# A two-layer graph network kernel: a shorter last chunk, normalization and store in four pieces, and frames made ahead of the first projection

### Which function is being tuned?

```python
# layer 0; layer 1 has the same shape: gather, weights per edge, frames, sum
h = relu(edge_feat @ W1 + b1)                    # [200000, 64]
w = (h @ W2 + b2).reshape(e, 4, 8, 8)            # four 8x8 matrices per edge
s_e, v_e = s[src], v[src]                        # gather of node rows
m0 = ALPHA * (einsum('ei,eio->eo', s_e * sh0, w_000)
              + C110 * einsum('eim,em,eio->eo', v_e, sh1, w_110))
m1 = ALPHA * (einsum('ei,em,eio->eom', s_e, sh1, w_011)
              + einsum('eim,eio->eom', v_e * sh0, w_101))
out = segment_sum(messages, dst, num_segments=n) + self_interaction

def _layernorm(x, axis=-1, eps=1e-05):
    m = jnp.mean(x, axis=axis, keepdims=True)
    v = jnp.var(x, axis=axis, keepdims=True)
    return (x - m) / jnp.sqrt(v + eps)
```

### What does the change do?

The last chunk has 12 tiles instead of 16: GpSimd gathers 12, TensorE makes the weights of 12, VectorE multiplies 12, and counts of the semaphores are filled up. The tiles left out hold padding alone. The normalization runs in four pieces of 25, 25, 24 and 24 blocks, interleaved; the squares go to ScalarE; each piece is stored by itself. Frames are made at the start of a round's first body rather than at its end. The column registers of the last two bodies and of the closing windows are all loaded ahead of the last round. The plan and the offsets are moved on at the start of a pass rather than at its end.

```diff
+PIECES = (slice(0, 25), slice(25, 50), slice(50, 74), slice(74, BLOCKS))
+LAST_TILES = -(-(N_EDGES - (CHUNKS - 1) * CHUNK) // GROUP) * GROUP_TILES
+LAST_HALVES = tuple(LAST_TILES // h for h in HALF_TILES)
...
-            sp.wait_ge(nodes_ready, 1)
-            sp.dma_start(x1.rearrange("(b p) f -> p b f", p=P), table[:, 0:BLOCKS, :]).then_inc(x1_stored, 16)
+            for a, piece in enumerate(PIECES):
+                sp.wait_ge(nodes_ready, a + 1)
+                sp.dma_start(x1.rearrange("(b p) f -> p b f", p=P)[:, piece, :], table[:, piece, :]
+                             ).then_inc(x1_stored, 16)
...
-                for t in range(TILES):
+                for t in range(tiles):
                     nc.gpsimd.indirect_dma_start(
...
+                if tiles < TILES:
+                    pool.inc_swdge_sem([s.rows_gathered[z]], [(TILES - tiles) * 16], mode="add")
...
+            def square_nodes(n, a):
+
+                act.wait_ge(centered, n * len(PIECES) + a + 1)
+                nc.scalar.activation(squared_nodes(PIECES[a]), table[:, PIECES[a], :], ACT.Square).then_inc(squared, 1)
...
+                    halves = LAST_HALVES[n] if last else H
...
-                        weigh(n, z1, r1, range(5, H))
+                        weigh(n, z1, r1, range(5, halves))
...
             def body0(...):
-                cols = load_columns(k)
+                if z == 0:
+                    make_frames(i, r, Steps(dve, frame_steps, (r - 1) * FRAME_STEPS))
                 if not tail:
                     projected = project(0, i + z, z1, r1, st)
...
-                if not tail:
+                if not last:
                     multiply(0, z1, r1, 3)
...
-                    sum_tiles(0, z1, r1, st)
+                    sum_tiles(0, z1, r1, st, LAST_TILES if last else TILES)
...
-                if z == 0:
-                    make_frames(i, r, Steps(dve, frame_steps, (r - 1) * FRAME_STEPS))
...
             def body1(...):
-                if not tail:
+                if not last:
                     multiply(1, z1, r1, 6)
...
-                if not tail:
+                if not last:
                     multiply(1, z1, r1, 7)
...
-                if not tail:
                     sum_tiles(1, z1, r1, st)
...
             def loop(n, count):
+                    dve.wait_ge(s.onehot_ready[1], r0)
+                    st.done(nc.vector.tensor_scalar(offs[:], offs[:], FEAT, None, ALU.add))
+                    st.need(st.done(nc.vector.tensor_scalar(plan[:, :, 0:TILES], ...)))
+                    dve.nop().then_inc(windows_moved, 1)
...
+                    cols = [load_columns(k) for k in range(CHUNKS - RING, CHUNKS + 1)]
-                    body(n, ROUNDS - 1, 0, r, st, True, False)
+                    body(n, ROUNDS - 1, 0, r, st, True, False, cols[0])
...
-                    body(n, ROUNDS - 1, 1, r, st, True, True)
-                    cols = load_columns(CHUNKS)
+                    body(n, ROUNDS - 1, 1, r, st, True, True, cols[1])
...
-                    dve.wait_ge(s.onehot_ready[1], r + 1)
-                    st.done(nc.vector.tensor_scalar(offs[:], offs[:], FEAT, None, ALU.add))
-                    st.done(nc.vector.tensor_scalar(plan[:, :, 0:TILES], plan[:, :, 0:TILES], float(P), None, ALU.add))
...
+            def center_nodes(a):      # reduce, mean, subtract of one piece
+            def add_squares(n, a):    # waits for ScalarE's squares, reduces them
+            def scale_nodes(n, a):    # waits for ScalarE's root, reciprocal, multiply
...
             def normalize(n):
+                last = len(PIECES) - 1
+                center_nodes(0)
+                for a in range(1, last + 1):
+                    center_nodes(a)
+                    add_squares(n, a - 1)
+                    if a > 1:
+                        scale_nodes(n, a - 2)
+                add_squares(n, last)
+                scale_nodes(n, last - 1)
+                scale_nodes(n, last)
```

More of the change, by code:

```diff
@@ L77, in need @@
         self.eng.wait_ge(self.sem, self.base + n)
-BODY_STEPS, PROLOGUE_STEPS, TAIL_STEPS = (8, 9), (5, 6), (10, 12)
+BODY_STEPS, PROLOGUE_STEPS, TAIL_STEPS = (8, 9), (7, 8), (8, 10)
 def build(nc, x, x_nodes, x_self, src, dst, dst_rows, sh, feat, rel, dist, identity, w1_0, b1_0, w2_0, si, w1_1, b1_1,
@@ L192, in build @@
         w2_scaled = sem("w2_scaled")
+        centered = sem("centered")
+        squared = sem("squared")
         var_ready = sem("var_ready")
@@ L332, in _ @@
             stream(0, count)
-            sp.wait_ge(nodes_ready, 1)
-            sp.dma_start(x1.rearrange("(b p) f -> p b f", p=P), table[:, 0:BLOCKS, :]).then_inc(x1_stored, 16)
+            for a, piece in enumerate(PIECES):
+                sp.wait_ge(nodes_ready, a + 1)
+                sp.dma_start(x1.rearrange("(b p) f -> p b f", p=P)[:, piece, :], table[:, piece, :]
+                             ).then_inc(x1_stored, 16)
             stream(1, count)
-            sp.wait_ge(nodes_ready, 2)
             whole = N_NODES // P
-            sp.dma_start(out[0:whole * P, :].rearrange("(b p) f -> p b f", p=P), table[:, 0:whole, :]
-                         ).then_inc(out_stored, 16)
+            for a, piece in enumerate(PIECES):
+                sp.wait_ge(nodes_ready, len(PIECES) + a + 1)
+                full = slice(piece.start, min(piece.stop, whole))
+                sp.dma_start(out[0:whole * P, :].rearrange("(b p) f -> p b f", p=P)[:, full, :], table[:, full, :]
+                             ).then_inc(out_stored, 16)
             sp.dma_start(out[whole * P:, :], table[0:N_NODES - whole * P, whole, :]).then_inc(out_stored, 16)
-            sp.wait_ge(out_stored, 32)
+            sp.wait_ge(out_stored, (len(PIECES) + 1) * 16)
         @block.gpsimd
@@ L353, in _, with gather @@
                                            bass.bass_isa.ReduceOp.max).then_inc(spans_known, 1)
-            def gather(n, z, r):
+            def gather(n, z, r, tiles=TILES):
                 s = layers[n]
@@ L380, in gather_all @@
                 with pool.Fori(0, count) as j:
-                    with pool.Fori(0, ROUNDS) as i:
+                    with pool.Fori(0, ROUNDS - 1) as i:
                         r = round_of(pool, j, i)
@@ L384, in gather_all @@
                             gather(n, z, r)
+                    r = round_of(pool, j, ROUNDS - 1)
+                    gather(n, 0, r)
+                    gather(n, 1, r, LAST_TILES)
                     reset_counts(n, round_of(pool, j, ROUNDS - 1))
@@ L390, in _ @@
             gather_all(0, count)
-            pool.wait_ge(x1_stored, 16)
+            pool.wait_ge(x1_stored, len(PIECES) * 16)
             gather_all(1, count)
@@ L580, in loop @@
                             hide(n, z, r0, half)
-                    act.wait_ge(windows_moved, (0 if n == 0 else count + 1) + j + 1)
+                    act.wait_ge(windows_moved, (0 if n == 0 else count) + j + 1)
                     copy_plan(n, 0, 0, r0, steps)
@@ L603, in loop, with squared_nodes, root_variances @@
                         body(ROUNDS - 1, z, r, True, steps)
-            def deviations(n):
-                act.wait_ge(var_ready, n + 1)
-                nc.scalar.activation(node_b[:], node_a[:], ACT.Sqrt, scale=1.0 / FEAT, bias=eps[:, 0:1]
-                                     ).then_inc(std_ready, 1)
+            def squared_nodes(piece):
+                return work[:, 0:BLOCKS * FEAT].rearrange("p (b f) -> p b f", f=FEAT)[:, piece, :]
+            def square_nodes(n, a):
+                act.wait_ge(centered, n * len(PIECES) + a + 1)
+                nc.scalar.activation(squared_nodes(PIECES[a]), table[:, PIECES[a], :], ACT.Square).then_inc(squared, 1)
+            def root_variances(n, a):
+                act.wait_ge(var_ready, n * len(PIECES) + a + 1)
+                nc.scalar.activation(node_b[:, PIECES[a]], node_a[:, PIECES[a]], ACT.Sqrt, scale=1.0 / FEAT,
+                                     bias=eps[:, 0:1]).then_inc(std_ready, 1)
+            def deviations(n):
+                square_nodes(n, 0)
+                for a in range(1, len(PIECES)):
+                    square_nodes(n, a)
+                    root_variances(n, a - 1)
+                root_variances(n, len(PIECES) - 1)
             square_lengths()
@@ L706, in loop @@
             def loop(n, count):
-                H = HALVES[n]
+                s, H = layers[n], HALVES[n]
                 def body(z, r, last):
@@ L712, in body @@
                         scatter(n, z, r)
+                        pe.sem_inc(s.weights_ready[z], H - LAST_HALVES[n])
                         return
+                    halves = LAST_HALVES[n] if last else H
                     if n == 0:
-                        weigh(n, z1, r1, range(2, H))
+                        weigh(n, z1, r1, range(2, halves))
                         sum_products(n, z1, r1, 0)
@@ L986, in multiply, with sum_tiles @@
                 ins.then_inc(s.weights_used[z], 1)
```

(63 more changed lines are left out.)

### Where does the old version spend its time?

The page is one execution under the profiler, slowest core; times in us unless marked ns, Lnnn a source line. Parts: engine busy times, 40 slices in busy tenths (PEclk is TensorE's granted clock), DMA queues, the critical chain, the costliest instruction groups (busy, mean ns, idle before and its releaser), DMA issues.

```text
span 4168.0 us, 76267 instructions
## 1 busy us (share of the span) xinstructions
PE 3391.4 (81%) x23178; PEld 1952.9 (47%) x23178; DVE 3469.6 (83%) x5246; ACT 2181.1 (52%) x6573; POOL 3004.4 (72%) x3143
## 2 busy tenths in 40 slices
PE   5777777777777777777459999999999999999995
PEld 3444444444444444444235555555555555555553
DVE  8888788888878888887759988888888888888887
ACT  3555555555555555555336655555555555555553
POOL 5777777777777777777277777777777777777772
PEclk7888888888888888888779999999999999999998
DMA  3111111111111111111212212122121212121212
GB/s 104 33 30 33 29 35 33 29 33 29 33 29 35 33 29 33 29 33 29 34 35 44 47 37 47 37 47 46 38 48 37 47 37 47 37 47 37 47 37 31
DMA packets 220966, 159.83 MB, mean 38 GB/s; under 512 B 125489, under 2 KB 194994, under 8 KB 220466
## 3 DMA queue, kind: packets, MB, share of 16 engines
q0 software_dynamic: 100352, 51.58, 8.6%
q1 hardware_dynamic: 84946, 90.16, 8.4%
q10 hardware_dynamic: 35650, 17.88, 1.6%
HBM read 148.94 MB, written 10.43 MB: 38 GB/s over the span
## 4 chain that ended last, share of the span: by engine, by line
POOL 42%; issue 25%; DVE 15%; PE 7%; DMA 7%; DVEq 2%; POOLq 0%; SPq 0%; ACT 0%; ACTq 0%
POOL rows L364 42%; PE red L687 4%; DVE prod L977 3%; DMA src<-in_src 3%; PE wps L674 2%; DMA rows<-in_x,src 2%; DMA rows<-x_rows,src 2%; DVE prod L983 1%; DVE q L1032 1%; DVEq L1060 1%; DVE q L1042 1%; DVE prod L970 1%; PE wps L667 1%; DVE table L1056 1%; DVE rest L998 0%
## 5 line engine op out<-in xcount | busy, mean ns | idle before, releaser
L364 POOL DMA_INDIRECT rows<-x_rows,src x1568 | 1509.8, 963 | 569.4 <-issue 564.9
L364 POOL DMA_INDIRECT rows<-in_x,src x1568 | 1493.8, 953 | 508.5 <-issue 494.6
L687 PE MATMUL red<-prod,ident 128*128 128x336 f32 (+1 forms) x4704 | 1492.2, 471 | 0.0
L687 PEld LDWEIGHTS red<-prod,ident 128*128 128x128 f32 x4704 | 883.0, 193 | 626.5 <-issue 180.9
L667 PE MATMUL wps<-bias_parts,ones 64*128 64x448 bf16 (+1 forms) x2352 | 479.8, 405 | 694.3 <-DVE prod L977 490.8
L983 DVE TENSOR_TENSOR prod<-wps,q 128x896 f32<-128x896 f32 x784 | 835.1, 1082 | 185.3 <-PE wps L674 168.2
L493 ACT ACTIVATE gap<-iota,slot_plan 128x128 bf16<-128x128 f32 x3136 | 935.6, 386 | 7.0
L674 PE MATMUL wps<-w_sb,hidden 64*128 64x448 f32 (+1 forms) x3920 | 753.6, 480 | 0.0
L511 ACT ACTIVATE sums<-red 128x336 f32<-128x336 f32 (+1 forms) x294 | 136.3, 464 | 1082.3 <-PE red L687 1081.7
L667 PEld LDWEIGHTS wps<-bias_parts,ones 64*128 64x128 bf16 x2352 | 115.3, 95 | 1230.7 <-DVE prod L977 607.2
L674 PE MATMUL wps<-w_oi,hidden 64*128 64x256 f32 (+1 forms) x2352 | 533.5, 579 | 0.0
(11 more groups left out here) (126 smaller groups left out, 3205.6 us busy)
## 6 DMA issues: line engine op xcount, KB each, us to landing
mlp<-in_dist SPq DMA_DIRECT2D x196, 256.0 KB
mlp<-in_feat SPq DMA_DIRECT2D x98, 256.0 KB
rows<-in_x,src POOLq DMA_INDIRECT x1568
rows<-x_rows,src POOLq DMA_INDIRECT x1568
frames<-frame ACTq DMA_DIRECT2D x49, 144.0 KB, 1.8
geo<-frames ACTq DMA_DIRECT2D x98, 72.0 KB
src<-in_src SPq DMA_DIRECT2D x196, 8.0 KB
geo<-in_sh ACTq DMA_DIRECT2D x98, 32.0 KB, 1.7
```

The source lines that it names most:

```text
L364: nc.gpsimd.indirect_dma_start(out=rows[z][:, t, :], out_offset=None, in_=table_rows, in_offset=bass.IndirectOffsetOnAxis(ap=src_sb[z][:, ...
L687: ins = nc.tensor.matmul(red[:, bank * 512:bank * 512 + cols], ident[:], pr[:, i, :, a:b, :], start=(i == 0), stop=(i == MUL - 1))
```

### What were the times without the change?

| | |
|---|---|
| median of 3 runs | 4162.87 us (4162.75 to 4166.69) |
| profiled execution, its own time | 4169.84 us |
| its span | 4168.0 us |
| granted TensorE clock, mean | 0.901 of full speed |
| PE busy | 3391.4 us (81%) |
| VectorE (DVE) busy | 3469.6 us (83%) |
| ScalarE (ACT) busy | 2181.1 us (52%) |
| GpSimd (POOL) busy | 3004.4 us (72%) |
| chain that ended last | POOL 42%, issue 25%, DVE 15%, PE 7%, DMA 7% |

### Faster or slower?

New time over old: 0.9951, so close to no change.

The changed kernel takes 4144.63 us (median, 4142.15 to 4146.56) against 4165.21 us (4162.75 to 4167.18) for the kernel before on the same chip (six executions of each; 4162.87 us was the median of the first three of the kernel before): a ratio of 0.9951, 95% interval 0.9938 to 0.9964, which is 20.6 us less (15 to 26 us). The profiled execution of it took 4144.45 us, its span is 4142.1 us. That of before took 4169.84 us, 4.6 us above its median, so the two spans differ by 25.9 us, more than the medians do. In the chain of work that ended last GpSimd has 61% where it had 42%, and VectorE 5% where it had 15%.

The account below looks back on a forecast made before the run. GpSimd's gathers, one every 1.25 us, were taken to bound both layers. Gains of 7.5 us (layer 0), 2.5 us (layer 1) and 17 us (normalization and stores) summed to 27 us, giving 4136 us, between 4127 and 4147.

Parts of the forecast that it names:

- moving the frames inside a round gains nothing in the steady state: Rounds of both layers: GpSimd issues a gather every 1.25 us and VectorE waits for rows, so moving frames gains nothing.
- the last full body of layer 0 starts about 3 us later than before: End of layer 0: rows come 5 us earlier, but frames (4 us) and three loads (2 us each) outlast the 6.76 us wait.
- 10.6 us had been summed: Behind layer 0's last full body leave: frames and a load 5.5 us, one multiply 1.8, half the 3.35 reduction, plan 1.6.
- layer 1 gives only 2.5 us: End of layer 1: the 3.44 us wait, 1.3 us of weights and 1.6 us of plan go; earlier loads cost 4 us.
- the term for the pieces: Normalization and store: VectorE needs 16 us instead of 18.7, the last store leaves 6 of 12; 8.5 us per layer, 17 together.
- The strongest way to a slower kernel: Layer 0 rounds: frames and unhidden loads cost 3 us beyond VectorE's spare 2 us, losing 50 us, about 4185 us; slower: 0.02.

### Why was the prediction right, and where its sum was off?

The prediction was 4136 us between 4127 and 4147 us, a gain of 27 us on 4163 us. The change measured 4144.63 us, 20.6 us less than before, so direction and range held and the gain was three quarters of the forecast.

**The main cause.** The kernel is an almost unbroken row of gathers on GpSimd, issued 1.25 us apart; the two rows of gathers were 4004.8 us of a span of 4168.0 us. So its time is set by the number and pace of the gathers and by what stands behind the last gather of a layer. The change cut the number, eight gathers fewer or 10.0 us, and the part behind them. With the normalization and stores in four pieces alone the kernel took 4152.91 us against 4164.44, 11.5 us less. With the last chunk at 12 tiles alone it took 4151.94 us, 12.5 us less. These two are the gain; the column loads brought forward took some of it back. With them put back in place in the changed kernel it took 4135.71 us against 4164.44, 28.7 us less instead of 20.6. A third and smaller part is the moving of the plan to the start of a pass: from the last window sum to the normalization VectorE took 1.59 us before and 0.41 us after, 1.2 us a layer. No run has it alone.

**That moving the frames inside a round gains nothing in the steady state** held as far as the medians can tell. GpSimd issued its gathers every 1.25 us with 0.30 us of issue between them before and after, and with the frames back at the end of the body the ratio to the kernel before was 0.995, where the whole change has 0.9951. The average step of layer 0 was shorter in all three traces with the frames ahead (1.2680 to 1.2690 us) than in the four with the frames at the end (1.2694 to 1.2713 us), about 3 us over the layer. One trace for each kernel doesn't settle whether the frames did that.

**That the last full body of layer 0 starts about 3 us later than before, as frames and three loads fill VectorE's wait for rows,** had the direction right and the size wrong. The body started 10.82 us behind the last gather where it had been 5.13 (2023.36 - 2018.23), 5.7 us more. With 5.0 us taken off for the four gathers that is 0.7 us later and not 3. The loads were overestimated at 2 us each: three of them left 4.43 us of issue, not 6, and VectorE came to this point 0.9 us earlier against the gathers. (By the clock of the two traces the body started 3.3 us earlier, since the last gather stood 9.0 us earlier, 5.0 us for the four gathers and the rest by their pace.) Behind it, the way to the normalization fell from 29.66 to 20.78 us, 8.9 us where 10.6 us had been summed: the plan gave 1.2 us and not 1.6, and VectorE came to new short waits, 0.82 us for ScalarE's sums the longest. The layer gave 3.2 us plus 5.0 us of gathers, 8.2 us against 7.5. That the sum came out so close is in part luck, as 2.3 us too much on one side met 1.7 us too much on the other.

**That layer 1 gives only 2.5 us** held: its last gather is 5.0 us earlier and the normalization stands 2.9 us further behind it, 2.1 us in all. The wait of 3.44 us for rows is gone. The last quarter that is not computed shortens the path by 1.3 us, from 7.81 to 6.53 us between the multiply of tiles 10 and 11 and the closing part (4118.95 to 4126.76, and 4102.85 to 4109.38). VectorE has less to do there but waits longer for the sums, 4.35 us instead of 1.80, for TensorE's last sum of products, 4.79 us in both kernels, ends that wait. The three loads stand open as 3.21 us, more than the 2.01 us reduction ahead of them covers. With the loads in place that idle time was 0.24 us. The way from the last projection to the normalization was 36.01 us in the kernel before, 37.40 in the changed one and 33.53 with the loads in place, so the loads cost 3.9 us where 4 had been put.

**The step that failed is the size of the term for the pieces,** 8.5 us a layer, 17 in both. It was 6.9 us behind layer 0 and 7.3 us behind layer 1, 14.2 in all. The normalization took 16.92 us and not 16. Without the squares, which went to ScalarE, 15.25 of its 18.71 us would be left, so more and smaller instructions cost 1.7 us, where 0.7 had been put. Four means and four reciprocals took 2.2 us where one of each had taken 1.05 us. The passes over the table grew too: one takes 3.42 us for 3136 elements a partition but 0.99 us for 800, where a quarter by elements is 0.87. The Trainium skill, page "VectorE: DVE Perf Modes", section on the TRN2 errata, says that operations that read SBUF pay a fixed extra latency for each instruction; this trace agrees, as the two sizes give a part of 0.16 us that doesn't shrink with the elements. The last store left 6.94 us and not 6: from the end of the last multiply (2057.78) to the first gather (2064.72), for a quarter of the bytes that had taken 12.05 us. It was issued at once, at 2057.80, and landed 5.6 us later, and the gather followed 1.3 us behind. The first piece, with no other store under way, had landed in 3.9 us; the last was issued while the second and the third were still under way. With one store for each table in the changed kernel, everything else kept, 11.0 us of the two stretches came back and the kernel lost 8.8 us. So overlapping the store, and not the faster normalization, is the larger part.

**What is left.** The terms as measured in the traces add up to 24.5 us, the medians to 20.6 us with an interval of 15 to 26. The gather stretches of one execution vary by some microseconds in pace: steps of 1.2710 and 1.2684 us in layer 0 of the two profiled executions are 4.1 us over the stretch, and the profiled execution of before was 4.6 us above its median. In layer 1 the steps of all six other traces were longer than in that of the kernel before, by 0.6 to 7.6 us over the stretch. Whether a part of the missing 4 us belongs to the change was not settled.

**The strongest way to a slower kernel,** VectorE falling behind in each round of layer 0, did not come about. Its premise was off: the prediction gave VectorE 2 us to spare in a round, but its waits for rows in layer 0 sum to 323.4 us in the kernel before, 6.6 us for each of the 49 rounds, and 199.3 us or 4.1 us a round were left in the changed kernel. Its sum was off as well: 3 us a round beyond what is spare would be 147 us in 49 rounds, and the 50 us named there fit 1 us.

### What carries over to other kernels?

Where one engine paces the whole kernel, price a change only by what it takes off that engine's count and by what stands between its last instruction and the end of the layer; a store behind a pass over a table is the first thing to cut into pieces there. Count the small instructions that cutting multiplies as well as the large ones. Work moved ahead of a wait is only free as long as the wait is there: the same change that removed four gathers removed the wait that the frames and the loads were to fill. Register loads should stand behind a long instruction or ahead of a wait that stays, one group at a time, rather than in one row.

### What did the runs show of the hardware?

Loading four column registers showed as 1.47 to 2.00 us of issue time where VectorE had only short instructions ahead, and as nothing behind a reduction of 2.01 us. Twelve registers in a row left 4.43 us open at the place where four had left 1.47 us, three times as much, and 3.21 us behind the same reduction. So a long instruction ahead hides about one group of four, and the rest of a row of loads stands open.

A store of the whole table, 1568 KB, landed 10.7 us after its issue. In four pieces the first, 400 KB, landed in 3.9 us, and the last, 384 KB, in 5.6 us with two others still under way. In both kernels the first gather that waited for the table came 1.3 us behind the landing.

Over 1500 indirect gathers in a row kept average steps of 1.268 to 1.271 us in layer 0 and 1.285 to 1.290 us in layer 1 in all seven profiled kernels, with 0.30 us between two of them. Single ones took 1.42 us instead of 0.94. Between the seven that is a spread of 5 us over layer 0 and 8 us over layer 1, as large as the smaller terms of the change.
